# Attention with three jobs in flight, compact projections, and the low parts on GpSimd

## The edit

The loop over rounds becomes eleven written-out stages over eight jobs. In a stage job w is projected, job y has its maxima taken, job x has its exponentials taken and its values weighed, and job z is finished. Banks 0 and 1 hold the scores for the maxima, 2 and 3 those for the exponentials, 4 and 5 the work of projections, 6 and 7 the weighed sums. The projections of q and k are compact, one matmul of 128 columns of weights and both sequences of the pair; high and low bf16 parts are split there, and two bf16 matmuls with a 0/1 matrix for each of four groups spread them to the padded layout, after which ScalarE copies them out. A weighing matmul takes the high and low values side by side (18 columns), so there are two for a head instead of four, and VectorE adds the two halves. All low parts of the exponentials are taken on GpSimd. Input x and the context are loaded whole at the start. The bias of the values and of the output projection is folded into one row vector, which GpSimd adds to x1.

In this cut, functions of the same name on different engines follow in the order SyncE, GpSimd, TensorE, ScalarE, VectorE; the removed lines are those of the listing above and are not repeated.

```diff
+        WORK = (4, 5)
+        SUMS = (6, 7)
+        SPARE = 2 * HEADS * (HD + 1)
...
+        ORDER = [("self", 0), ("self", 1), ("self", 2), ("cross", 0), ("self", 3), ("cross", 1), ("cross", 2), ("cross", 3)]
+        JOBS = [Job(i, a, u) for i, (a, u) in enumerate(ORDER)]
+        def stages(stage):
+            known = [None] * 3 + JOBS + [None] * 3
+            for i in range(len(JOBS) + 3):
+                stage(*known[i:i + 4])
...
+            for b in (0, 1):
+                sp.dma_start(xT_all[:, b * T:(b + 1) * T], x_cols[b]).then_inc(S("xT_loaded"), 16)
             sp.dma_start(wa[:, 0:COLS_A["wq2"][0]], pack_a[:, 0:COLS_A["wq2"][0]]).then_inc(S("wa_loaded"), 16)
+            sp.dma_start(xT_all[:, 2 * T:TOK].rearrange("d (b t) -> d b t", b=B - 2), x_cols[2:B].rearrange("b d t -> d b t")
+                         ).then_inc(S("xT_more_loaded"), 16)
+            sp.dma_start(x_all[:], x_rows.rearrange("b t d -> t b d")).then_inc(S("x_loaded"), 16)
...
+            def power(job):
+                pool.wait_ge(S("ln_var"), job.i + 1)
+                g.tensor_tensor(rstd[job.a][:], var_eps[job.a][:], neg_half[:, 0:2], ALU.pow).then_inc(S("ln_rstd"), 1)
+            def low_probs(job, p):
+                for j in range(J):
+                    pool.wait_ge(S("exp_ready"), job.before(p) * 4 + (j + 1))
+                    g.tensor_tensor(p_low[p][j][0:job.K], probs[p][j][0:job.K], p_high[p][j][0:job.K], ALU.subtract
+                                    ).then_inc(S("probs_ready"), 1)
+            def add_output_bias(c):
+                pool.wait_ge(S("x1_turned"), c.u + 1)
+                g.tensor_tensor(c.both(x1_all), c.both(x1_all), out_bias[:].rearrange("q (b d) -> q b d", b=1)
+                                .broadcast_to([P, 2, D]), ALU.add).then_inc(S("x1_biased"), 1)
+            def stage(z, x, y, w):
+                if z and z.a == "self":
+                    power(z)
+                if x:
+                    low_probs(x, 0)
+                if z and z.a == "cross":
+                    power(z)
+                if x:
+                    low_probs(x, 1)
+                if w and w.a == "cross":
+                    if w.u == 0:
+                        pool.wait_ge(S("out_bias_ready"), 2)
+                    add_output_bias(w)
...
+            def compact(job, what):
+                a, b = job.a, job.u * 2
+                if job.u == 0:
+                    pe.wait_ge(S(f"{a}_narrow"), 2)
                 if a == "self":
+                    src = xT_all[:, b * T:(b + 2) * T]
+                    pe.wait_ge(S("xT_loaded"), 32)
+                    if job.u:
+                        pe.wait_ge(S("xT_more_loaded"), 16)
+                elif what == "q":
+                    src = x1T[:]
+                    pe.wait_ge(S("x1_copied"), job.u + 1)
                 else:
+                    src = cT_all[:, b:b + 2, :].rearrange("d b c -> d (b c)")
+                    pe.wait_ge(S("cT_loaded"), 16)
+                dst = bank[WORK[0] if what == "q" else WORK[1]]
+                mm(dst[:, 0:2 * (T if what == "q" else job.K)], narrow[a][what][:], src, start=True, stop=True).then_inc(S("compacted"), 1)
+            def select(job, what):
+                width = 2 * (T if what == "q" else job.K)
+                if what == "q":
+                    pe.wait_ge(S("low_ready"), job.i * 2 + 2)
+                for half in (0, 1):
+                    if what == "k":
+                        pe.wait_ge(S("kept_parts"), job.i * 4 + half + 1)
+                    for gi in (2 * half, 2 * half + 1):
+                        out = bank[WORK[half]][:, (gi % 2) * width:(gi % 2 + 1) * width]
+                        mm(out, sel[what][0][:, gi, :], high_of[what][:, 0:width], start=True, stop=False)
+                        last = mm(out, sel[what][1][:, gi, :], low_of[what][:, 0:width], start=False, stop=True)
+                    last.then_inc(S("selected"), 1)
...
+            def exp_scores(job, p, j0):
+                if job.i + p + j0 > 0:
+                    pe.wait_ge(S("exp_ready"), job.before(p) * 4 + j0)
+                if j0 == 0:
+                    pe.wait_ge(S("qm_ready"), job.done(p))
+                for gi in range(G):
+                    for j in (j0, j0 + 1):
+                        rows = slice(32 * j, 32 * j + 32)
+                        last = mm(bank[2 + j % 2][0:job.K, gi * T:(gi + 1) * T], job.kT(p)[rows, gi, :],
+                                  job.qT(p)[rows, gi, :], start=True, stop=True)
                         if gi == G - 1:
                             last.then_inc(S("scoresT"), 1)
 
+            def weigh(job, p, j0):
+                if job.i and j0 == 0:
+                    before = JOBS[job.i - 1]
+                    pe.wait_ge(S("summed"), before.done(p))
+                    if before.a == "cross":
+                        pe.wait_ge(S("cross_sum_done"), before.u + 1)
+                K = job.K
                 for j in (j0, j0 + 1):
+                    pe.wait_ge(S("probs_ready"), job.before(p) * 4 + (j + 1))
                     for gi in range(G):
                         h = 4 * gi + j
+                        out_h = bank[SUMS[p]][:, 2 * h * (HD + 1):2 * (h + 1) * (HD + 1)]
+                        v_h = job.v(p)[0:K, h].rearrange("k two d -> k (two d)")
+                        mm(out_h, p_high[p][j][0:K, gi, :], v_h, start=True, stop=False)
+                        last = mm(out_h, p_low[p][j][0:K, gi, :], v_h, start=False, stop=True)
                     last.then_inc(S("weighed"), 1)
 
...
+            def stage(z, x, y, w):
+                if x:
+                    exp_scores(x, 0, 0)
+                if y:
+                    max_scores(y, 0, 0)
+                if z and z.a == "cross":
+                    turn_attention(z)
+                if w:
+                    if w.i:
+                        pe.wait_ge(S("v_ready"), JOBS[w.i - 1].done(1))
+                    if w.i > 1:
+                        pe.wait_ge(S("qm_ready"), JOBS[w.i - 2].done(1))
+                    if w.a == "cross":
+                        turn_x1(w)
+                    compact(w, "k")
+                    compact(w, "q")
+                if x:
+                    exp_scores(x, 0, 2)
+                if z and z.a == "cross":
+                    output_projection(z)
+                if y:
+                    max_scores(y, 0, 2)
+                if w:
+                    select(w, "q")
+                if x:
+                    weigh(x, 0, 0)
+                    exp_scores(x, 1, 0)
+                if y:
+                    max_scores(y, 1, 0)
+                if w:
+                    select(w, "k")
+                if x:
+                    weigh(x, 0, 2)
+                    exp_scores(x, 1, 2)
+                if w:
+                    project_values(w, 0)
+                    project_values(w, 1)
+                if y:
+                    max_scores(y, 1, 2)
+                if x:
+                    weigh(x, 1, 0)
+                if y:
+                    turn_maxes(y, 0, w)
+                if x:
+                    weigh(x, 1, 2)
+                if y:
+                    turn_maxes(y, 1, w)
+                if w and w.i == 0:
+                    find_output_bias()
+            pe.wait_ge(S("pool_consts"), 26)
+            pe.wait_ge(S("sel_ready"), 6)
...
+            def keep_parts(job, what):
+                width = 2 * (T if what == "q" else job.K)
+                to = qT_of[job.set][:] if what == "q" else job.kT_all()
+                for half in (0, 1):
+                    act.wait_ge(S("selected"), job.i * 4 + (0 if what == "q" else 2) + half + 1)
+                    dst = to[:, 2 * half:2 * half + 2].rearrange("p g b t -> p (g b t)")
+                    src = bank[WORK[half]][:, 0:2 * width]
+                    if what == "q":
+                        ins = sc.activation(dst, src, ACT.Copy)
+                    else:
+                        ins = sc.activation(dst, src, ACT.Identity, bias=is_max[:])
+                    ins.then_inc(S("kept_parts"), 1)
...
+            def stage(z, x, y, w):
+                if x:
+                    exps_of(x, 0, 0)
+                if z and z.a == "cross":
                     for p in (0, 1):
+                        act.wait_ge(S("attn2_turned"), z.n(p))
+                        sc.activation(a2T[:, p * T:(p + 1) * T], bank[SUMS[p]][:, SPARE:SPARE + T], ACT.Copy
+                                      ).then_inc(S("a2_copied"), 1)
+                if w:
+                    if w.a == "cross":
+                        act.wait_ge(S("x1_turned"), w.u + 1)
+                        sc.activation(x1T[:], bank[WORK[0]][:, 0:2 * T], ACT.Copy).then_inc(S("x1_copied"), 1)
+                    keep_high(w, "k")
+                    keep_high(w, "q")
+                if x:
+                    exps_of(x, 0, 2)
+                if w:
+                    keep_parts(w, "q")
+                if x:
```

(107 more changed lines are left out.)

566 lines of the change are left out of this document (157 added, 409 removed).

## What the kernel has to compute

```python
def self_attention(x, Wq, Wk, Wv):                   # B=8, S=128, D=128
    q, k, v = ((x @ W.T).reshape(B, S, 16, 8) for W in (Wq, Wk, Wv))
    energy = jnp.einsum('bqhd,bkhd->bhqk', q, k)
    attn = jax.nn.softmax(energy / jnp.sqrt(jnp.float32(D)), axis=-1)
    return jnp.einsum('bhqk,bkhd->bqhd', attn, v).reshape(B, S, D)

def cross_attention(q, k, v, Wq, bq, Wk, bk, Wv, bv, Wo, bo):   # k = v = ctx, 8 x 77 x 128
    qh, kh, vh = proj(q, Wq, bq), proj(k, Wk, bk), proj(v, Wv, bv)
    scores = jax.nn.softmax(jnp.einsum('bhqd,bhkd->bhqk', qh, kh) / np.sqrt(8), axis=-1)
    return jnp.einsum('bhqk,bhkd->bqhd', scores, vh).reshape(B, S, D) @ Wo + bo
```

## Where the time went without the edit

| | |
|---|---|
| time, median of 3 runs | 461.77 us (457.49 to 461.92) |
| the profiled execution | 457.7 us |
| its span | 455.9 us |
| PE busy | 291.5 us, 64% |
| VectorE (DVE) busy | 320.1 us, 70% |
| ScalarE (ACT) busy | 168.7 us, 37% |
| GpSimd (POOL) busy | 185.9 us, 41% |
| time on the chain that ended last | DVE 39%, PE 30%, issue 13%, POOL 8%, ACT 4% |

### Profiler output for the unedited kernel

The page is one execution under the profiler, slowest core; times in us unless marked ns, Lnnn a source line. Parts: engine busy times, 40 slices in busy tenths (PEclk is TensorE's granted clock), DMA queues, the critical chain, the costliest instruction groups (busy, mean ns, idle before and its releaser), DMA issues.

```text
span 455.9 us, 10401 instructions
## 1 busy us (share of the span) xinstructions
PE 291.5 (64%) x3613; PEld 235.3 (52%) x3613; DVE 320.1 (70%) x1383; ACT 168.7 (37%) x316; POOL 185.9 (41%) x256
## 2 busy tenths in 40 slices
PE   0579599779868658269950576377866786575322
PEld 0458378559646546149850254356754575464001
DVE  0678777886886573875006546999999999636685
ACT  0334352253443331023320257356655564122341
POOL 5041372364344541077750414556655555101001
PEclk9958656755955755569995658666777665565555
DMA  7700000100010000024612000000000000000001
GB/s 282 241 14 12 20 4 13 30 12 12 0 30 0 23 1 24 1 57 143 185 61 93 0 1 3 1 2 2 1 0 0 0 0 1 0 1 0 1 0 46
DMA packets 13616, 15.01 MB, mean 33 GB/s; under 512 B 3663, under 2 KB 10425, under 8 KB 13459
## 3 DMA queue, kind: packets, MB, share of 16 engines
q1 hardware_dynamic: 12563, 12.75, 8.9%
q0 software_dynamic: 1024, 1.89, 1.4%
HBM read 11.18 MB, written 3.67 MB: 33 GB/s over the span
## 4 chain that ended last, share of the span: by engine, by line
DVE 39%; PE 30%; issue 13%; POOL 8%; ACT 4%; DMA 3%; SPq 1%; DVEq 1%; POOLq 0%; ACTq 0%
DVE hT L1757 11%; DVE best L1755 9%; PE bank L680 6%; POOL parts_all L490 5%; PE bank L893 4%; DVE self_max L1394 3%; PE bank L906 3%; PE bank L842 2%; PE bank L938 2%; DMA wa<-pack_a 1%; PE bank L763 1%; PE bank L762 1%; DVE h_max L1865 1%; DVE x_all L1684 1%; PE bank L748 1%
## 5 line engine op out<-in xcount | busy, mean ns | idle before, releaser
L1757 DVE MATCH_REPLACE8 hT<-best,hT 128x96 f32<-128x96 f32 x192 | 44.0, 241 | 0.0
L490 POOL TENSOR_TENSOR parts_all<-probs_odd 128x512 bf16<-128x512 f32 (+1 forms) x16 | 20.0, 1269 | 44.6 <-ACT probs_odd L1146 44.6
L1001 PE MATMUL bank<-wa,kept 128*96 128x128 f32 x64 | 13.5, 380 | 34.3 <-DVE kept L1767 34.3
L1755 DVE MAX8 best<-hT 128x8 f32<-128x96 f32 x192 | 32.9, 243 | 0.0
L680 PE MATMUL bank<-xT_in,wa 128*128 128x128 f32 x128 | 24.1, 374 | 10.5 <-DMA wa<-pack_a 10.5
L1146 ACT ACTIVATE probs_odd<-bank 128x512 f32<-128x512 f32 (+1 forms) x32 | 16.4, 596 | 34.2 <-PE bank L734 34.2
L1001 PEld LDWEIGHTS bank<-wa,kept 128*96 128x96 f32 x64 | 10.1, 173 | 36.5 <-DVE kept L1767 36.2
L538 POOL TENSOR_TENSOR rstd<-var,neg_half 128x4 f32<-128x4 f32 x8 | 8.2, 1031 | 50.5 <-DVE var L1678 50.5
L680 PEld LDWEIGHTS bank<-xT_in,wa 128*128 128x128 f32 x128 | 23.4, 287 | 10.5 <-issue 10.5
L1010 PEld LDWEIGHTS bank<-vw,hid 96*32 96x32 f32 x512 | 23.4, 155 | 8.6 <-ACT hid L1266 8.6
L1010 PE MATMUL bank<-vw,hid 96*32 96x17 f32 x512 | 24.3, 216 | 5.6 <-ACT hid L1266 5.6
(11 more groups left out here) (324 smaller groups left out, 1032.6 us busy)
## 6 DMA issues: line engine op xcount, KB each, us to landing
w_in<-w SPq DMA_DIRECT2D x16, 256.0 KB, 2.8
wb<-pack_b SPq DMA_DIRECT2D x1, 1405.5 KB, 9.2
y_dram<-x3T_all SPq DMA_DIRECT2D x2, 512.0 KB, 6.5
xb_dram<-x_all SPq DMA_DIRECT2D x16, 64.0 KB, 1.6
got_all<-y_dram SPq DMA_DIRECT2D x2, 512.0 KB, 4.3
wa<-pack_a SPq DMA_DIRECT2D x1, 776.0 KB, 6.2
wa<-pack_a SPq DMA_DIRECT2D x1, 641.5 KB, 4.5
xT_in<-x_cols SPq DMA_DIRECT2D x8, 64.0 KB, 1.9
```

The source lines that it names most:

```text
L490: g.tensor_tensor(p_low[at][j][0:K], probs[at][j][0:K], p_high[at][j][0:K], ALU.subtract).then_inc(S("probs01_ready"), 1)
L1001: last = pe.transpose(bank[3 + h][0:SEEN, i * P:(i + 1) * P], kept[p][:, 4 * h + i, :], ident)
L1755: step = v.max(best[p][:, r, i, :], src[:, i, :])
L1757: step = v.match_replace(work[p][:, i, :], best[p][:, r, i, :], src[:, i, :], TAKEN)
```

## On the chip

The kernel now needs 5.2% less time.

The changed kernel takes 434.78 us (median of 4 runs, 431.43 to 436.67), the kernel before 459.63 us in the same comparison. The ratio is 0.948, with a 95% interval of 0.944 to 0.953: faster by about 5%, 24.9 us. Times here are medians of the runs that stood within 1.5% of the fastest run of their kernel; this leaves out two of four runs of the kernel with half of the low parts on VectorE (442.5 and 442.6 us) and one of four of the kernel with wide projections (444.4 us), with which both medians would be 439.8 us, the cost of 5.0 us that a later expectation names.

The account below looks back on a forecast made before the run. POOL and the seam between stages were to set the pace: start at 14 us, fill 19, eight stages about 123, tail 5, attention ending near 161 instead of 176, 15 us earlier. From 461.8 (profiled 457.7) it predicted 443 us, range 421 to 462.

Parts of the forecast that it names:

- one phase after another: Attention before the change: no engine full in a 37.2 us round of two jobs; the order of phases sets it.
- fill, start and tail: Attention's ends: start at 14 us after loading more input first, two stages of fill 19 us, tail 5 us.
- POOL and the seam between stages set the pace: Attention stages: GpSimd's eight low parts per job and the waits before the next stage bound them; eight stages about 123 us.
- a seam of 3 to 5: Between stages: last weighing, turned maxima, scores, exponential and handovers, about 3 us; about 5.3 where a self job finishes.
- the low part itself: GpSimd's low parts of the exponentials: four in a row take 5.42 us, so a job's eight take 10.8.
- the stages: Attention's eight stages together: about 123 us; 15.4 us a stage, or 19 if fixed orders string three jobs' waits together.
- the last eight weighing matmuls: Seam between stages: the next stage waits 0.9 us for them, taken as an eighth of 7.5.

## Review

### Why the prediction was right in its time and wrong in its pace setter

**The main cause.** 443 us were forecast, 434.8 measured. The gain is 24.9 us by the medians and 26.3 by the profiled spans, 24.7 of those in attention, where the forecast had 15. It comes from lighter work placed in an overlap of three jobs; neither brought it alone in the kernels that were run. With the stages kept and most of the old work put back (four weighings of 9 columns, wide fp32 projections, half of the low parts on VectorE) attention ended at 168.7 us: 7.4 of the 24.7 us, of which the whole kernel, at 455.5 us, kept 2.7. With the light work kept and two jobs in flight the kernel took 479.1 us, slower than before. The lighter work is worth 17 us of attention inside the stages, by one execution of each kernel. Undoing the weighing alone cost 10.3 us of kernel time, undoing the compact projections 4.3, which is less certain, as its single runs overlap with the changed kernel's. Moving half of the low parts back to VectorE cost nothing clear of noise (435.5 us), so the share of that move is not shown.

The same weighing put alone into the kernel before brought nothing (ratio 1.001). PE was done sooner but waited for the low parts, and in each full round one low part on VectorE took up to 3.5 us instead of 1.5 while GpSimd ran two of its own. Whether the weighing would pay there without that collision, or the other two lighter parts would, was not tried.

**Right: one phase after another.** The prediction said that no engine was full before and that the order set the round. No engine was (PE 30 of 37.2 us in a round). A job went from 18.6 us to 15.9 in a full stage, though no single engine is full now either (PE 13.2 of 15.9). With one job fewer in flight the same work took 23.5 us a job.

**Right: fill, start and tail, nearly.** Predicted were a start at 14 us, a fill of 19 and a tail of 5; the trace has the first projection at 11.72, the first scores for exponentials at 29.90 (a fill of 18.2) and 3.9 from the end of the last low part to 151.45. Together 4.2 us better than thought.

**Wrong: "POOL and the seam between stages set the pace".** This is the step that failed. The eight low parts of a job were to take 10.8 us, with a seam of 3 to 5 behind them. They take 8.3. In the full stage that was followed they have a seam of 4.5 and another 3.4 us in which POOL waits for exponentials in the middle of the stage, because PE and ACT are still selecting and copying the next job's projections.

What sets a full stage instead is a ring through the engines: the power of the layer norm on GpSimd, its application on VectorE (2.05 us), selection, weighing and scores on PE, an exponential on ScalarE, then values, maxima, sums and statistics on VectorE. With half of the low parts taken from POOL (4.7 us busy in a stage of 15.6) the kernel took 435.5 us, where POOL as the pace setter would have made it 15 to 30 faster. With half of each low part left out altogether it became only 7.8 faster, where about 30 would have gone. The step holds in the last two stages, which project nothing: GpSimd's low parts are about a third of the chain of waits there, and halving them took 3.0 us from the two.

**Wrong in size: the low part itself.** 1.355 us each (four in 5.42) was read from the kernel before, where VectorE did its own low parts at the same time. POOL and VectorE in that kernel (two timelines):

```profile
96.08 2.93 POOL L490 TENSOR_TENSOR parts_all<-probs_all 77x512 bf16<-77x512 f32 x2
```

```profile
96.58 2.97 DVE L1409 TENSOR_TENSOR parts_all<-probs_all 77x512 bf16<-77x512 f32 x2
```

Both took 1.5 us for each operation while they ran side by side; apart, POOL takes 1.04 us and VectorE 0.64 (in the run with half of them on VectorE). Moving the operations took away a collision as well as work. By the Trainium skill ("GPSIMD Engine Reference", Specifications) GpSimd's SBUF interfaces are shared with VectorE, with contention when a VectorE instruction has two SBUF inputs; these rows agree, and VectorE's maxima, which read one bank, kept their 0.69 us beside busy POOL.

**Near for a wrong reason: the stages.** 123 us were predicted for eight and 117.6 measured (29.9 to the end of the last low part at 147.55). The forecast had 86.4 us of low parts and 36.6 of seams. The trace has 64.9 of low parts, 27.1 of seams, and 25.6 between the low parts of a stage, mostly waits, for which the forecast had nothing. That these errors nearly cancel is luck, and that the time fell inside the range owes something to it. One small term was misread as well: 0.9 us for the last eight weighing matmuls is an eighth of 7.5 us, but those 64 matmuls stood among three times as many others. Eight took 0.40 us in the changed kernel.

### What to carry to other kernels

Measure a lighter part in the order in which it will live: the same halved weighing was worth 10 us in an overlap of three jobs, where it lies on the ring that sets a stage, and nothing in the old rounds. When an engine's operations are to be costed after a move, take their duration from a stretch in which the other engine that shares their memory path is quiet. Where every engine works in a fixed order, the depth of the overlap can be worth more than any one engine's load: with one job fewer in flight the same work cost 44 us here. An engine that does not set one kind of stage can set another, so look at the chain of waits in each kind.

### What the runs showed of the hardware

**An unrelated operation became three times as long.** The application of the layer norm on VectorE (128 x 128, one SBUF input, SBUF output), min/median/max ns, in the changed kernel and then in the one with two jobs in flight, where POOL is idle at that time:

```profile
L1363 DVE TENSOR_SCALAR got_all<-y_sum,self_mv,self_rstd x8: 749/1063/1076, 46.5 to 112.5; 128x128 f32<-128x128 f32 x8
```

```profile
L1365 DVE TENSOR_SCALAR got_all<-y_sum,self_mv,self_rstd x8: 336/341/346, 46.3 to 137.7; 128x128 f32<-128x128 f32 x8
```

In the changed kernel's stage at 64.8 us it starts together with POOL's low parts and takes as long as one of them (1.04 us), twice in a row: 2.05 us on the chain instead of about 0.6. With low parts of 0.61 us it took 0.63. It seems to wait each time for the POOL operation that is running. The Trainium skill ("SBUF — State Buffer", SBUF: two separate sides) calls the pair of ports that VectorE and GpSimd share an exclusive lock held for a whole instruction. The Trainium skill says so of a VectorE instruction in a two-port mode or with two SBUF inputs; these durations agree with a lock, and no run here shows in which mode this operation ran. The two low parts that ran side by side in the kernel before agree less: a pair took 1.47 us, less than 1.04 and 0.64 in turn.

**The columns of a small matmul cost next to nothing.** In the changed kernel weighing matmuls of 18 columns follow each other on the chain after 0.03 us, as those of 9 did; what was saved on PE is their number.

**Like stages were granted different clocks.** The changed kernel's stage with PE busy 13.2 of 15.9 us was granted 0.50, and the same stage with half of the low parts on VectorE, with the same 163 matmuls, 0.72. The share of time that PE is busy does not order them. With two jobs in flight and then in the stages with the old work (us, then busy time and count on PE, PEld, DVE, ACT and POOL, granted clock, DMA share, GB/s):

```profile
45.22:68.73 23.51, 14.66 (x160) 10.23 (x160) 11.25 (x27) 7.92 (x16) 8.87 (x10) 0.50 0.01 2
```

```profile
74.20:90.50 16.30, 14.41 (x222) 11.48 (x222) 14.55 (x33) 7.41 (x15) 4.75 (x6) 0.71 0.01 3
```

The stage with PE busy 62% of the time had the lower clock and that with 88% the higher. So a difference between two windows is read as the work's only where their clocks are the same.
